# A 13x13 depthwise convolution stage: turning the result back with VectorE's 32x32 transposes instead of TensorE

### What does this kernel compute?

```python
x = x + _L0_conv_ref(_gn(x), ...)     # layer 0: group norm, qkv, channel attention, projection
x = x + _L1_conv_ref(_gn(x), ...)     # layer 1
# _L1_conv_ref(v): three terms per channel, each with its own batch norm
out = _bn(_dwconv(v, w_large, 6), ...) + _bn(_dwconv(v, w_small, 1), ...) + _bn(v, ...)
```

### What was edited?

TensorE's nine fills and DVE's nine copies per group go. ACT writes `cv_res` so that, in each 32-partition quadrant (two image rows of the tile), a block of 32 columns holds 16 channels x 2 tile rows; DVE transposes those 32x32 blocks straight from `cv_res` to `cv_rows` (SBUF to SBUF), in three turns of four instructions. After that a partition is (quadrant, channel, half of the image), and a quadrant holds two adjacent image rows of a tile. So a store is four DMAs, one per quadrant: 32 partitions, four runs of two image rows (1536 B) each. The eight PSUM banks all go to the convolution (NCB=8).

```diff
-    NCB = 4
-    NBB = 3
-    TPB = 4
-    FILLS = NBAND * OJ // TPB
+    NCB = 8
+    TURNS = 3
+    IB = OI // 2
+    IBT = IB // TURNS
+    QUADS = P // 32
+    TY = 2
...
-        res = sb("res", [P, 2, NBAND, OJ, GRP, BAND])
-        rows = sb("rows", [P, NBAND, TH, W])
+        res = sb("res", [P, 2, GRP, OJ, IB, 2])
+        rows = sb("rows", [P, IB, TY, W])
...
-            def store(g, bd):
-
-                act.wait_ge(rows_done, g * FILLS + (bd + 1) * (FILLS // NBAND))
-                act.dma_start(out3[bass.ds(g * GRP, GRP), bd * BAND * TH * W:(bd + 1) * BAND * TH * W]
-                              .rearrange("c (t n) -> c t n", t=BAND),
-                              rows[:, bd].rearrange("p y x -> p (y x)")).then_inc(out_done[bd], 16)
+            def store(g, n):
+
+                act.wait_ge(rows_done, g * TURNS + n + 1)
+                for q in range(QUADS):
+                    y = TH - TY - TY * q
+                    v = out3[bass.ds(g * GRP, GRP), (n * IBT * TH + y) * W:]
+                    act.dma_start(bass.AP(v.tensor, v.offset, [[IB * TH * W, 2 * GRP], [TH * W, IBT], [1, TY * W]]),
+                                  rows[q * 32:(q + 1) * 32, n * IBT:(n + 1) * IBT].rearrange("p i y x -> p i (y x)")).then_inc(
+                                      out_done[n], 16)
...
                 if inner or g >= 2:
-                    act.wait_ge(back_done, g * FILLS - FILLS)
+                    act.wait_ge(rows_done, g * TURNS - TURNS)
...
-                    nc.scalar.activation(res[:, par, :, :, c, :],
-                                         cbank[c % NCB][:, 0:NPIX].rearrange("p (j b i) -> p b j i", b=NBAND, j=OJ),
+                    nc.scalar.activation(res[:, par, c].rearrange("p j i two -> p j two i"),
+                                         cbank[c % NCB][:, 0:NPIX].rearrange("p (j two i) -> p j two i", j=OJ, two=2),
...
-            def bring(g, n):
...
-                V.tensor_copy(dst, src).then_inc(rows_done, 1)
+            def turn(g, par, n):
+
+                dve.wait_ge(res_done, g * GRP + GRP)
+                if not at(g, 0):
+                    dve.wait_ge(out_done[n], g * (16 * QUADS))
+                for ib in range(n * IBT, (n + 1) * IBT):
+                    src = res[:, par, :, :, ib].rearrange("p c j i -> p j c i")
+                    dst = rows[:, ib].rearrange("p y (j x) -> p j y x", j=OJ)[:, :, ::-1, ::-1]
+                    ins = V.transpose(dst, src)
+                ins.then_inc(rows_done, 1)
...
-            ORDER = ("N0", "L3", "N1", "B0", "B1", "L0", "B2", "N2", "B3", "B4", "L1", "B5", "N3", "B6", "L2", "B7", "B8")
+            ORDER = ("N0", "L3", "N1", "B0", "L0", "N2", "B1", "L1", "N3", "B2", "L2")
...
-            def back(g, par, n):
...
-                for k in range(TPB):
-                    ins = nc.tensor.transpose(bbank[n % NBB][:, k * P:(k + 1) * P],
-                                              res[:, par, bd, q * TPB + k].rearrange("p c i -> p (c i)"), ident[:, :])
-                ins.then_inc(back_done, 1)
...
-                    f = c - FIRST_BACK
-                    if (inner or g >= 1) and 0 <= f < FILLS:
-                        if f == 0:
-                            pe.wait_ge(res_done, g * GRP)
-                        back(g - 1, 1 - par, f)
```

More of the change, by code:

```diff
@@ L1536, in stage_depthwise @@
         late = sb("late", [P, GRP, 2, ERUN], F16)
-        res = sb("res", [P, 2, NBAND, OJ, GRP, BAND])
-        rows = sb("rows", [P, NBAND, TH, W])
+        res = sb("res", [P, 2, GRP, OJ, IB, 2])
+        rows = sb("rows", [P, IB, TY, W])
         cbank = [ctx.enter_context(nc.psum_tensor(f"cv_cb{i}", [P, 512], F32)) for i in range(NCB)]
-        bbank = [ctx.enter_context(nc.psum_tensor(f"cv_bb{i}", [P, 512], F32)) for i in range(NBB)]
         late_zero = sem("late_zero")
@@ L1546, in stage_depthwise @@
                                                                   sem("hi_last_done"), sem("lo_last_done"))
-        conv_done, res_done, back_done, rows_done = (sem("conv_done"), sem("res_done"), sem("back_done"),
-                                                     sem("rows_done"))
-        out_done = [sem(f"out_done{i}") for i in range(NBAND)]
+        conv_done, res_done, rows_done = sem("conv_done"), sem("res_done"), sem("rows_done")
+        out_done = [sem(f"out_done{i}") for i in range(TURNS)]
         block = ctx.enter_context(nc.Block())
@@ L1674, in step @@
                 if not inner and g >= NG:
-                    for bd in range(NBAND):
-                        store(g - 1, bd)
+                    for n in range(TURNS):
+                        store(g - 1, n)
                     return
@@ L1695, in _ @@
             run(act, step, tail=NG - 2)
-            for bd in range(NBAND):
-                act.wait_ge(out_done[bd], 16 * NG)
+            for n in range(TURNS):
+                act.wait_ge(out_done[n], 16 * QUADS * NG)
         @block.vector
@@ L1777, in step @@
                     if kind == "B" and back:
-                        bring(g - 1, n)
+                        turn(g - 1, 1 - par, n)
                     elif kind == "N" and more:
@@ L1789, in _ @@
         def _(pe):
-            FIRST_BACK = 2
             WARM = 48
             for n in range(WARM):
-                nc.tensor.transpose(bbank[0][:, n % TPB * P:(n % TPB + 1) * P], ident[:, :], ident[:, :])
-            def back(g, par, n):
-                if not (at(g, 0) and n < NBB):
-                    pe.wait_ge(rows_done, g * FILLS + n - NBB + 1)
-                bd, q = n // (FILLS // NBAND), n % (FILLS // NBAND)
-                for k in range(TPB):
-                    ins = nc.tensor.transpose(bbank[n % NBB][:, k * P:(k + 1) * P],
-                                              res[:, par, bd, q * TPB + k].rearrange("p c i -> p (c i)"), ident[:, :])
-                ins.then_inc(back_done, 1)
+                nc.tensor.transpose(cbank[NCB - 1][:, n % 4 * P:(n % 4 + 1) * P], ident[:, :], ident[:, :])
             def channel(g, c):
```

### Where does the old version spend its time?

One profiled execution on the slowest core, in us unless ns is written; L12 is line 12 of the kernel. 1 busy time (PEld: TensorE's weight loads), 2 busy tenths in 40 slices (PEclk: granted clock), 3 DMA queues, 4 the chain that ended last, 5 costly groups with the idle time before them and its releaser, 6 DMA issues. The chain is left out here.

```text
span 2813.2 us, 51079 instructions
## 1 busy us (share of the span) xinstructions
PE 2590.7 (92%) x17366; PEld 1877.7 (67%) x17366; DVE 2522.6 (90%) x3527; ACT 1483.8 (53%) x1939; POOL 90.2 (3%) x155
## 2 busy tenths in 40 slices
PE   0069999999999999999999699998899999999998
PEld 0035666666666666666666466666699999999997
DVE  7978999999999999999999799998888888888884
ACT  0033444555555644555323277777566666666663
POOL 0010000010000000000000100000200000000000
PEclk9999999999999999999999899998799999999999
DMA  9964112322323223313000499998999999999996
GB/s 394 414 212 141 51 40 93 104 87 74 106 83 97 81 81 105 98 70 92 35 18 1 169 366 364 369 367 308 259 282 291 291 293 292 299 295 288 290 287 185
DMA packets 339015, 546.39 MB, mean 194 GB/s; under 512 B 126454, under 2 KB 237868, under 8 KB 338860
## 3 DMA queue, kind: packets, MB, share of 16 engines
q1 hardware_dynamic: 311616, 463.69, 52.4%
q10 hardware_dynamic: 26764, 79.19, 8.4%
q0 software_dynamic: 480, 1.51, 0.2%
HBM read 363.88 MB, written 180.44 MB: 193 GB/s over the span
## 5 line engine op out<-in xcount | busy, mean ns | idle before, releaser
L903 PE MATMUL qk_qb<-qk_xhi,whi 128*128 128x384 f16 x2592 | 846.6, 327 | 9.1 <-DVE qk_pool L765 7.2
L903 PE MATMUL qk_qb<-qk_xlo,whi 128*128 128x384 f16 x2592 | 846.4, 327 | 0.0
L903 PE MATMUL qk_qb<-qk_xhi,wlo 128*128 128x384 f16 x2592 | 846.4, 327 | 0.0
L780 DVE SCALAR_TENSOR_TENSOR qk_dw<-qk_pool,qk_wd,qk_dw 128x768 f32<-128x768 f32 (+2 forms) x864 | 836.2, 1012 | 3.9 <-ACT qk_dw L573 3.8
L765 DVE TENSOR_REDUCE qk_pool<-qk_qb 128x192 f32<-128x768 f32 x432 | 414.7, 960 | 69.3 <-PE qk_qb L903 52.5
L903 PEld LDWEIGHTS qk_qb<-qk_xhi,whi 128*128 128x128 f16 x2592 | 254.1, 98 | 173.0 <-issue 8.4
L903 PEld LDWEIGHTS qk_qb<-qk_xhi,wlo 128*128 128x128 f16 x2592 | 254.0, 98 | 168.4 <-issue 1.4
L903 PEld LDWEIGHTS qk_qb<-qk_xlo,whi 128*128 128x128 f16 x2592 | 254.0, 98 | 162.9 <-issue 1.2
L1814 PE MATMUL cv_cb<-cv_hi,cv_toep 128*128 128x288 f16 x1536 | 349.2, 288 | 9.7 <-ACT cv_res L1685 7.5
L1820 PE MATMUL cv_cb<-cv_hi_next,cv_toep 128*128 128x288 f16 x1536 | 347.3, 287 | 0.0
L1685 ACT ACTIVATE cv_res<-cv_cb,cv_cst 128x288 f32<-128x288 f32 x384 | 187.9, 502 | 297.7 <-PE cv_cb L1820 237.7
(11 more groups left out here) (209 smaller groups left out, 3572.3 us busy)
## 6 DMA issues: line engine op xcount, KB each, us to landing
cv_toep<-toeplitz_scratch SPq DMA_DIRECT2D x384, 256.0 KB, 7.1
cv_raw<-patch_scratch SPq DMA_DIRECT2D x192, 325.0 KB, 7.7
st_x<-in_x SPq DMA_DIRECT2D x24, 2304.0 KB, 17.2
pr_xb<-in_x SPq DMA_DIRECT2D x24, 2304.0 KB, 12.2
out<-cv_rows ACTq DMA_DIRECT2D x72, 768.0 KB, 7.5
qk_xf<-in_x SPq DMA_DIRECT2D x69, 768.0 KB, 4.1
patch_scratch<-cv_raw SPq DMA_DIRECT2D x39, 832.0 KB, 11.6
patch_scratch<-pr_turned SPq DMA_DIRECT2D x36, 832.0 KB, 11.6
```

Of the source, the lines that this page charges most:

```text
L780: V.scalar_tensor_tensor(acc, pool[:, o, r + y:r + y + n, x:x + PW], wd[:, o, k:k + 1], acc, ALU.mult, ALU.add).then_inc(taps_done, 1)
L903: ins = nc.tensor.matmul(qbank[s % NQB][:, h, 0:2 * W], w[:, b, o * P:(o + 1) * P], x[:, par, j // 2, b, at_row:at_row + 2 * W], start=n = ...
```

### What were the times without the change?

| what | value |
|---|---|
| runs | 2813.41, 2816.15, 2817.19 us; median 2816.15 |
| span of the profiled execution | 2813.2 us |
| busy over the span | PE 92%, DVE 90%, ACT 53%, POOL 3% |
| depthwise stage | 1977 to 2813 us, 24 groups |
| DMA in that stage | mean busy share of 16 engines about 1.05 in its middle, 292 GB/s |

### What was predicted before the run?

Before, TensorE bounds the step at 33.4 us; after, 30.3 was expected: 23 x (33.4 - 30.3) = 71 us plus 4 at the start, 75 off 2813.2, plus 2.95, gives 2741 us. Forecast range 2718 to 2765 (0.59), widened to 2822.

### What happened to the run time?

Change in run time: -2.5%.

The changed kernel takes 2745.61 us, the median of four runs (2742.41 to 2750.94), beside 2816.67 us of the kernel before in the same session; the ratio is 0.975, 95% interval [0.974, 0.977]. The forecast was 2741 us, so the size is right within 5 us. The profiled execution has a span of 2744.3 us.

A forecast was written before the change was run, and what follows sets the result against it.

The forecast's parts named there:

- PE's 29.5 us a step, and the gain from its transposes: TensorE's step: 36 transposes (3.9 us) go, floor 29.5 us; 90 us saved over 23 steps if it stays the bound.
- DMA's floor, 28.7 to 31.2 us: Loads and stores of a step: 28.7 us if queues alternate at 430 GB/s, 31.2 if a third of the passing is lost.
- 30.3 us as a middle between two floors: Step length, taken midway between PE's 29.5 and the DMA's 31.2 us because four close floors will not overlap perfectly.
- The next wait is for a Toeplitz load: PE's channels until a Toeplitz load's use shrink from 14.6 to 12.9 us; loads land after 10.3 us at worst.
- Start, -4 us: First group: with eight banks PE runs past eviction waits of 3.53 and 3.95 us; up to 7.5 may go, 4 counted.
- End, +1 us: Tail: twelve transposes take 6.1 us against 5.47 for nine copies, and four issues stand behind the last turn; some 1 us more.
- DVE: Vector engine in a step: nine copies go, twelve transposes of 0.51 us come (low end 0.47); floor 28.6 us.
- rival of no change: On DVE: the transpose streams at half the copies' rate, some 0.9 us each, floor 33.3 us, 2814 us; chance 0.06.
- ACT: ScalarE in a step: twelve issues of 0.62 us, 2.5 a block of four, evictions at no extra cost; 28.4 us busy.
- Eight banks as the cover of the issue blocks: Eight PSUM banks let PE run seven channels (12.9 us) past an eviction delayed by four issues (2.5 us) on ACT.
- slower rival: DMA engines, channels 7 to 15: 32-partition stores stop the loads, floor 35.8 us, 55 us more, 2871 us; chance 0.18.
- Half of the gain lost: DMA in a step: half of the passing is lost, floor 32.5 us, 2795 us (2765 to 2812); chance 0.17.

The follow-up runs named there:

- a2: The changed kernel with each of the twelve stores of a step writing only a quarter of its bytes and packets, same number of issues: 2722.4 us.
- a4: The changed kernel with four matmul PSUM banks and 36 dummy transposes a step given back to TensorE: 2816.6 us, ratio 1.0002.
- d1: The changed kernel without the three matmuls of each channel that read the late loads; all loads, copies and stores stay: 2733.1 us.
- b2: The changed kernel with four PSUM banks for the matmuls in place of eight: 2746.3 us.
- b3: The kernel before, its transposes and copies kept, with each third of its result stored by four 32-partition DMAs with 1.5 KB runs: 2832.1 us.
- a1: The changed kernel with the raw loads' issue slots moved from channels 8, 9, 11, 13 to 6, 9, 12, 15: 2749.9 us.
- c1: The changed kernel with the raw loads from the third group on issued by the GpSimd queue in place of SyncE's: 2745.4 us.
- b1: The changed kernel with each turn made twice, so 24 transposes a step on the vector engine: 2832.2 us.
- a3: The changed kernel with each third of the result stored by one 128-partition DMA with 6 KB runs in place of four: 2757.1 us.

### Why was the prediction right, and where it was not?

- **PE's 29.5 us a step, and the gain from its transposes:** right (29.58 busy in the change, 29.47 a step in a2, nothing left in a4).
- **DMA's floor, 28.7 to 31.2 us:** the range held, the sum in it was short. The step that failed is the rate at which packets pass beside each other: 430 GB/s, taken from 6 KB stores. In the change's window it was 398, with the store at half of it. Over the six windows of 2 us in which one step's stores move (2429 to 2433 and 2448 to 2456 us) 2.33 MB of stores and as many of loads passed in 12 us, 388 GB/s. Put into the same working, 2.36 MB at half of 398 take 11.9 us, and the loads that pass, as many bytes, would have needed 2.36 MB / 367 GB/s = 6.4 us alone: 25.0 + 11.9 - 6.4 = 30.5 us, or 30.8 with 388, where d1 measured 30.4. That accounts for the 2 us that the sum was short, not for its last tenths. The prediction let one of the three stores fall beside raw loads; from 2434 to 2446 us, where most of a step's raw loads pass, no store packet moves.
- **30.3 us as a middle between two floors** hit 30.25 by luck: the reason given was that four floors do not overlap perfectly, but with fewer store bytes all the engines' work fits into 29.47 us (a2), and what is left above that is the DMA's own floor near 30.4. 23 x (33.4 - 30.25) = 72 us.
- **The next wait is for a Toeplitz load:** right. Landing times stayed within the 12.9 us (at most 11.3), and PE waited all the same; in the wait shown above the load was issued late.
- **Start, -4 us:** wrong. The eviction waits went and load waits took their place; b2 has the same time without the eight banks.
- **End, +1 us:** from the start of the last series on DVE to the end 2813.2 - 2801.25 = 11.95 us before, 2744.3 - 2730.56 = 13.7 after: +1.8. In the tail an issue takes 8.56 / 12 = 0.71 us, dearer than the 0.62 counted.
- **DVE:** 0.47 us a transpose, the low end, not 0.51; 28.2 us a step against 28.6. The rival of no change asked for 0.9.
- **ACT:** four issues 1.90 us in the block shown and 2.26 in those after 2713 us, not 2.48; evictions 29 ns dearer where nothing was counted. 21.6 + 12 x 0.48 = 27.3 us against 28.4. Eight banks as the cover of the issue blocks: not needed (b2).
- **The slower rival:** b3 excludes it as put. It waits for no load, and the loss it does show sits on ACT.
- **Half of the gain lost:** would need a floor of 32.5 us; d1 shows 30.4.

With 72 us from the steps, nothing from the start and 2 us given back at the end, the sum is 70 us; 71 were measured. The forecast's 75 is the 4 of the start too many.

### What carries over to other kernels?

When work leaves the bounding engine, add up the floors of the others, and the DMA's as well, from stretches of the trace with one kind of traffic each: here the DMA's floor, not the engine's, set what was kept. To tell a late load from a full set of DMA engines, lighten the engine that waits: if the step keeps its length while the DMA engines stay busy, look for fewer bytes first; here two other orders of issue (a1, c1) gained nothing, and a quarter of the store bytes (a2) gained all. A block of DMA issues on an engine that also evicts was cheap here where the data was ready ahead of it (the change, a4), and cost the wait and the issues together where it was not (b1, b3).

### What did the runs show of the hardware that I had not expected?

- A 32-partition store of four runs takes ACT 0.48 us to issue in the block shown and 0.57 in the blocks after 2713 us, about the 0.55 of one 128-partition store; twelve in a row take 0.71 each.
- Stores in 1536-byte packets let loads keep half of the bytes, over a whole step as in the window shown; with 6 KB packets the step was 0.7 us longer (a3), though they need a quarter of the issues.
- An eviction in its new order, with writes at 8-byte steps, takes 531 ns in place of 502.
- SP's issue of two raw loads slows from 1.37 to 2.57 us in the burst; what makes it do so was not tried.
